# A macaron block on one core: the softmax bias and the low part of the attention output move from VectorE to GpSimd

## The chip, the cores and the metric

The kernel runs on one core of a Trainium2 chip. The metric is the device time of one execution in microseconds (us). The kernel before takes 2157.68 us, the median of three runs (2157.03 to 2161.99). In what follows PE is TensorE, DVE is VectorE, ACT is ScalarE, POOL is GpSimd, and SP is SyncE, which here does nothing but issue DMAs.

## The reference

The input is `x`, 8 sequences of 512 tokens with 512 channels, float32, so 4096 tokens. Three layers follow each other:

```python
x = x + 0.5 * ffn(layernorm(x), w_gate_up, w_proj)     # layer A
x = x + attention(layernorm(x), Wq, Wk, Wv, Wo)        # layer B
x = x + 0.5 * ffn(layernorm(x), w_gate_up, w_proj)     # layer C

# ffn: weights made ternary in groups of 64
gate, up = split(x @ ternary(w_gate_up).T)             # 2048 + 2048 columns
h = silu(gate) * up
y = rms_norm(h) @ ternary(w_proj).T

# attention: 32 heads of 16 channels, a window of 128 keys
q, k, v = x @ Wq.T, x @ Wk.T, x @ Wv.T
scores = q k^T / 4 against the own block of 128 keys and the one before it, masked
out = softmax(scores) @ v ;  return out @ Wo.T
```

## The kernel before, in words

The 4096 tokens are 32 blocks (`NB`) of 128 tokens, one token to a partition. Every value that goes into a matmul as a moving or fixed operand with float32 accuracy is split in two float16 parts: a high part, which ACT writes as a rounded copy, and a low part, the difference of the value and its high part. Each pair is multiplied part by part.

After a start in which the weights are quantised and transposed, each engine runs its own copy of one loop `for step in range(STEPS): step_of(step)`. There is no scheduler: the order on an engine is the order in which `step_of` is written for that engine, and each engine is held back by semaphores alone. A block takes 8 steps for each of its stages, and constants (`UP_A`, `SCORES`, `SPLIT_O`, ...) say at which step a stage of block b takes place (`block_at(step, offset)` for what happens once per block, `group_at` for the eight groups of four heads). In the middle of the kernel the stages of several blocks lie in one another, so that every step holds one quarter of a feed-forward layer and one group of attention heads. I number the steps by step mod 8 and call them steps 0 to 7:

- Every step, on PE: the scores of one group into `ps_s` (L953), the gate and up products of one quarter of A or C into `ps_g` and `ps_u` (L919), the down products of the quarter before (L964), and the product of probabilities and values of an earlier group into `ps_o` (L976). Steps 0 to 3 hold quarters of A, steps 4 to 7 quarters of C.
- Step 0 ends on PE with the sum of squares of C (L936) and the Q projection, step 1 with K, step 3 with V, step 4 with the sum of squares of A, and step 7 with the projection by `Wo` (L942 into `ps_m`, from `ot`).
- Every step, on DVE: masked scores and their row maxima (L773, four heads), `exp_bias` from the maxima (L834, 128x4), the low part of the probabilities of the group before (L747), `hid` (gate, L756, and up, L762), and the low part of the hidden values (`h_lo`, L747). In the even steps `normalise_o` also reads `ps_o`, sums, and writes a quarter of `o_norm` (L783 to L788). PE writes the next pair of groups into the same `ps_o` only after that (semaphore `d_on`).
- Every step, on ACT: `tanh` of the gate (L525), the four exponentials of the group (L618), `h_hi` (L521), the squares of `hid` (L635), and the high part of the probabilities (L641).
- On POOL: the running sum of the squares (L492, with two folds, L496 and L499, after the fourth quarter), the low parts of the three normalised inputs `xh` (L460, steps 6, 7 and 2), and the inverse roots and normalised inputs `xhat` (L451, L455, in steps 1, 4 and 6).

In step 6 the last quarter of `o_norm` of a block is made. ACT then writes its high part into `oh` (L521), DVE the low part (L747), SP issues the transposing DMA `ot<-oh` (`SPLIT_O`), and PE reads `ot` at the end of step 7 (`WO_AT`). The first block of each sequence has no block before it, so its scores are 128x128 instead of 128x256 and its probabilities half as large; that holds for 8 of the 32 blocks.

## Time and profile before

| | before |
|---|---|
| median of three runs | 2157.68 us |
| the profiled execution | 2157.68 us, its span 2155.9 us |
| PE busy | 1957.3 us, 91% |
| DVE busy | 1691.1 us, 78% |
| ACT busy | 1391.6 us, 65% |
| POOL busy | 803.5 us, 37% |
| all DMA queues | 103 GB/s on average |

The span is the time from the first to the last instruction that the profiler recorded; 1.8 us of the execution lie around it. Busy times are unions of an engine's instructions, and a matmul's end is modelled, so the number that tells something on PE is the time in which it sat idle and for whom. A wait for several semaphores is put down to the one that came last.

### The profile page before, as it was taken

The page shows a single profiled execution, that of the slowest core. Times are in us where ns is not written, and L with a number is a line of the kernel's source. Part 1 is how long each engine was busy: PE and PEld are TensorE (multiplying, and loading weights), DVE is VectorE, ACT ScalarE, POOL GpSimd, SP SyncE. Part 2 cuts the span into 40 slices and gives each one's busy share as a digit, 9 for nine tenths or more (in the row PEclk, how much of TensorE's full clock was granted, in tenths as well). Part 3 has the DMA queues.
Part 4 walks back from the last instruction along what each step waited for, and adds up shares of the span by engine and source line. Part 5 has one row for each costly group of instructions (what it writes and reads, how often), then busy time and mean ns, then how long its engine had stood idle before and what let it go on. Part 6 is the DMA issues. An engine that isn't in the chain of part 4 may idle for free. (4 is left out here: it accounts for less than half of the span.)

```text
span 2155.9 us, 61838 instructions
## 1 busy us (share of the span) xinstructions
PE 1957.3 (91%) x24960; PEld 1435.5 (67%) x24960; DVE 1691.1 (78%) x4411; ACT 1391.6 (65%) x2341; POOL 803.5 (37%) x689
## 2 busy tenths in 40 slices
PE   2448799999999999999999999999999999999777
PEld 1426477777777777776777777776777777777455
DVE  8965688878887888878887888878887888878773
ACT  7735666666666666666666676666666666666562
POOL 0022343434444443434344444334344444433222
PEclk9668899999999999999999999999999999999889
DMA  4223565657665565656656675546666576546651
GB/s 167 86 89 55 99 114 110 110 87 119 103 105 104 95 122 110 107 92 114 109 100 104 94 124 110 106 92 115 106 103 102 94 124 112 106 84 114 113 100 20
DMA packets 759837, 222.15 MB, mean 103 GB/s; under 512 B 744704, under 2 KB 744704, under 8 KB 759040
## 3 DMA queue, kind: packets, MB, share of 16 engines
q1 hardware_dynamic: 759552, 218.20, 56.1%
q8 instruction: 197, 3.23, 0.6%
q14 instruction: 88, 0.72, 0.1%
HBM read 25.17 MB, written 8.39 MB: 16 GB/s over the span
## 5 line engine op out<-in xcount | busy, mean ns | idle before, releaser
L618 ACT ACTIVATE masked<-masked,exp_bias,exp_scale 128x256 f32<-128x256 f32 (+1 forms) x1024 | 502.2, 562 | 56.0 <-DVE exp_bias L834 54.3
L773 DVE CUSTOM_DVE_ANT_0 masked<-ps_s,mask 128x256 f32<-128x256 f32 (+1 forms) x1024 | 338.2, 386 | 191.6 <-PE ps_s L953 190.7
L521 ACT ACTIVATE h_hi<-hid 128x512 f16<-128x512 f32 x256 | 160.8, 628 | 263.0 <-DVE hid L762 251.5
L492 POOL TENSOR_TENSOR acc_A<-acc_A,sq 128x512 f32<-128x512 f32 x96 | 126.8, 1321 | 456.8 <-ACT sq L635 449.7
L747 DVE TENSOR_TENSOR h_lo<-hid,h_hi 128x512 f16<-128x512 f32 x256 | 198.2, 774 | 112.7 <-ACT h_hi L521 109.9
L747 DVE TENSOR_TENSOR prob<-masked,prob 128x1024 f16<-128x1024 f32 (+1 forms) x256 | 281.8, 1101 | 5.7 <-ACT prob L641 5.5
L492 POOL TENSOR_TENSOR acc_C<-acc_C,sq 128x512 f32<-128x512 f32 x96 | 122.5, 1276 | 383.2 <-ACT sq L635 383.2
L525 ACT ACTIVATE hid<-ps_g 128x512 f32<-128x512 f32 x256 | 151.2, 591 | 173.2 <-PE ps_g L919 173.1
L919 PE MATMUL ps_g<-xt_C,wgu_t 128*128 128x128 f16 x4096 | 253.9, 221 | 9.2 <-DMA xt_C<-xh 9.2
L919 PE MATMUL ps_g<-xt_A,wgu_t 128*128 128x128 f16 x4096 | 257.8, 222 | 0.5 <-DMA xt_A<-xh 0.5
L919 PEld LDWEIGHTS ps_g<-xt_C,wgu_t 128*128 128x128 bf16 x4096 | 232.3, 99 | 32.4 <-issue 19.4
L919 PEld LDWEIGHTS ps_g<-xt_A,wgu_t 128*128 128x128 bf16 x4096 | 236.6, 100 | 22.9 <-issue 18.5
L919 PE MATMUL ps_u<-xt_C,wgu_t 128*128 128x128 f16 x4096 | 250.4, 219 | 0.0
L919 PE MATMUL ps_u<-xt_A,wgu_t 128*128 128x128 f16 x4096 | 249.7, 219 | 0.0
L641 ACT ACTIVATE prob<-masked 128x1024 f16<-128x1024 f32 (+1 forms) x256 | 239.3, 935 | 0.5
L919 PEld LDWEIGHTS ps_u<-xt_C,wgu_t 128*128 128x128 bf16 x4096 | 234.9, 98 | 0.0
L919 PEld LDWEIGHTS ps_u<-xt_A,wgu_t 128*128 128x128 bf16 x4096 | 234.2, 98 | 0.0
L762 DVE SCALAR_TENSOR_TENSOR hid<-ps_u,h_scale_u,hid 128x512 f32<-128x512 f32 x252 | 188.9, 750 | 56.3 <-DVE hid L756 40.6
L976 PEld LDWEIGHTS ps_o<-v,pt 128*128 128x128 f16 x3584 | 122.8, 96 | 142.5 <-issue 98.8
L976 PE MATMUL ps_o<-v,pt 128*128 128x33 f16 x3584 | 129.9, 178 | 71.4 <-DVE o_norm L788 52.8
L756 DVE SCALAR_TENSOR_TENSOR hid<-hid,ps_g 128x512 f32<-128x512 f32 x256 | 174.1, 680 | 22.6 <-ACT hid L525 22.5
L460 POOL TENSOR_TENSOR xh<-xhat,xh 128x512 f16<-128x512 f32 x96 | 130.3, 1357 | 113.9 <-ACT xh L521 113.9
(150 smaller groups left out, 3189.8 us busy)
## 6 DMA issues: line engine op xcount, KB each, us to landing
stream<-in_L_attn_x_dram SPq DMA_DIRECT2D x32, 256.0 KB, 3.1
pt<-prob SPq DMA_TRANSPOSE x512, 3.2
out_dram<-stream SPq DMA_DIRECT2D x32, 256.0 KB, 2.6
stream<-in_L_ffn_w_gate_up_dram SPq DMA_DIRECT2D x4, 1024.0 KB, 5.7
prob<-in_L_ffn_w_gate_up_dram SPq DMA_DIRECT2D x4, 1024.0 KB, 5.7
stream<-in_L_ffn_w_proj_dram SPq DMA_DIRECT2D x2, 1024.0 KB, 4.8
prob<-in_L_ffn_w_proj_dram SPq DMA_DIRECT2D x2, 1024.0 KB, 4.7
stream<-in_L_attn_Wq_dram SPq DMA_DIRECT2D x1, 1024.0 KB, 5.6
```

Source lines behind the costliest of these rows:

```text
L460: pool.tensor_tensor(out=dst, in0=src, in1=hi, op=ALU.subtract).then_inc(done, 1)
L492: pool.tensor_tensor(out=acc[s][:, :], in0=acc[s][:, :], in1=sq[:, (step - 1) % 2, :], op=ALU.add).then_inc(g_acc[s], 1)
L521: act.activation(dst, src, ACT.Copy, scale=scale).then_inc(done, 1)
L525: act.activation(hid[:, step % 2, :], ps_g[:, :], ACT.Tanh, scale=0.5 * 2.0 ** -XS_LOG2).then_inc(a_tanh[s], 1)
L618: t = act.activation(p, p, ACT.Exp, bias=exp_bias[:, 4 * g + h:4 * g + h + 1], scale=exp_scale[:, 0:1])
L641: act.activation(prob_part(prob[:, g % 2, 0, :, :, :], b), prob_f32(b, g), ACT.Copy).then_inc(a_ph, 1)
L747: dve.tensor_tensor(out=dst, in0=src, in1=hi, op=ALU.subtract).then_inc(done, 1)
L756: dve.scalar_tensor_tensor(out=hid[:, step % 2, :], in0=hid[:, step % 2, :], scalar=1.0, in1=ps_g[:, :], op0=ALU.add, op1=ALU.mult).then_i ...
L762: dve.scalar_tensor_tensor(out=dst, in0=ps_u[:, :], scalar=scale, in1=hid[:, step % 2, :], op0=ALU.mult, op1=ALU.mult).then_inc(d_h[s], 1)
L773: m = dve.tensor_tensor_reduce(masked[:, g % 2, 2 * pair + o, first:2 * P], ps_s[:, o * CH + pair * 2 * P + first:o * CH + (pair + 1) * 2 ...
L919: t = pe.matmul(bank[:, j * P:(j + 1) * P], wgu_t[:, k, at:at + P], xt[s][:, part, k, :], start=(k == 0 and part == 0), stop=(k == KD - 1 ...
L976: t = pe.matmul(ps_o[:, at:at + VW], pt[:, g % 2, part, half, 2 * pair + o, :], v[:, place - 1 + half, hd, 0:VW], start=(n == 0), stop=(n ...
```

## The change

Four things are written otherwise; what is computed is the same.

1. `exp_bias` (256 instructions of 128x4) goes from DVE to POOL; its semaphore `d_bias` is now `g_bias`.
2. The low part of `oh` (32 instructions of 128x512) goes from DVE to POOL, as the last thing of POOL's step; its semaphore `d_ol` is now `g_ol`. ACT makes the high part of `oh` after the exponentials of the step, no longer ahead of them.
3. On POOL the low part of `xh` stands ahead of `exp_bias`, and both ahead of the running sums of squares, behind which `xh` stood.
4. On DVE `normalise_o` comes after the gate (L756) and after the addition of the attention output (L867), and no longer ahead of the two.

```diff
@@ sync
-                    sp.wait_ge(d_ol, b + 1)
+                    sp.wait_ge(g_ol, b + 1)
@@ gpsimd, step_of
                     power(rms_inv["C"], sq_mean["C"], d_sqm["C"], g_rms["C"], b)
+                for s, offset in SPLITS:
+                    b = block_at(step, offset)
+                    if b is not None and (s != "A" or b > 0):
+                        low(xh[:, 1, :], xhat[:, :], xh[:, 0, :], a_xh[s], b + 1, g_xl[s])
+                b, g = group_at(step, SCORES)
+                if b is not None:
+                    pool.wait_ge(d_mx, 16 * b + 2 * g + 2)
+                    need(pool, a_exp, 8 * (b - 1) + g + 1)
+                    pool.tensor_scalar(exp_bias[:, 4 * g:4 * g + 4], row_max[:, 4 * g:4 * g + 4], neg_exp_scale[:, 0:1],
+                                       prob_bias[:, 0:1], ALU.mult, ALU.add).then_inc(g_bias, 1)
                 s, bf, c = ffn_at(step - 1)
 ...
-                for s, offset in SPLITS:
-                    b = block_at(step, offset)
-                    if b is not None and (s != "A" or b > 0):
-                        low(xh[:, 1, :], xhat[:, :], xh[:, 0, :], a_xh[s], b + 1, g_xl[s])
-
                 for s, offset in (("B", XHAT_B), ("C", XHAT_C), ("A", XHAT_A)):
 ...
                         norm_apply(s, b)
+                b = block_at(step, SPLIT_O)
+                if b is not None:
+                    low(oh[:, 1, :], o_norm[:, :], oh[:, 0, :], a_oh, b + 1, g_ol)
@@ scalar, step_of
-                b = block_at(step, SPLIT_O)
-                if b is not None:
-                    need(act, t_o, 16 * b)
-                    copy(oh[:, 0, :], o_norm[:, :], d_on, 4 * b + 4, a_oh)
                 b, g = group_at(step, SCORES)
                 if b is not None:
-                    act.wait_ge(d_bias, 8 * b + g + 1)
+                    act.wait_ge(g_bias, 8 * b + g + 1)
 ...
                     t.then_inc(a_exp, 1)
+                b = block_at(step, SPLIT_O)
+                if b is not None:
+                    need(act, t_o, 16 * b)
+                    copy(oh[:, 0, :], o_norm[:, :], d_on, 4 * b + 4, a_oh)
@@ vector, step_of
                     masked_max(b, g)
-                    dve.wait_ge(d_mx, 16 * b + 2 * g + 2)
-                    need(dve, a_exp, 8 * (b - 1) + g + 1)
-                    dve.tensor_scalar(exp_bias[:, 4 * g:4 * g + 4], row_max[:, 4 * g:4 * g + 4], neg_exp_scale[:, 0:1],
-                                      prob_bias[:, 0:1], ALU.mult, ALU.add).then_inc(d_bias, 1)
 ...
-                b, g = group_at(step, NORM)
-                if b is not None and g % 2:
-                    normalise_o(b, g // 2)
 ...
                                              op0=ALU.mult, op1=ALU.add).then_inc(d_x2, 1)
+                b, g = group_at(step, NORM)
+                if b is not None and g % 2:
+                    normalise_o(b, g // 2)
 ...
-                b = block_at(step, SPLIT_O)
-                if b is not None:
-                    take_lo(oh[:, 1, :], o_norm[:, :], oh[:, 0, :], a_oh, b + 1, d_ol)
```

What stands on POOL from step 5 to step 7 of a block in the middle, before. `rms_inv_A` is step 5, the next four rows are step 6, the last two step 7.

```order
L451 TENSOR_TENSOR rms_inv_A<-sq_mean_A,neg_half 128x1 [waits d_sqm_A]
L492 TENSOR_TENSOR acc_C<-acc_C,sq 128x512 [waits g_acc_C,a_sq_C]
L460 TENSOR_TENSOR xh<-xhat,xh 128x512 [waits a_xh_A]
L451 TENSOR_TENSOR rstd_B<-var_eps_B,neg_half 128x1 [waits d_ve_B]
L455 TENSOR_SCALAR xhat<-stream,mean_var_B,rstd_B 128x512 [waits g_rstd_B,g_xl_A]
L492 TENSOR_TENSOR acc_C<-acc_C,sq 128x512 [waits g_acc_C,a_sq_C]
L460 TENSOR_TENSOR xh<-xhat,xh 128x512 [waits a_xh_B]
```

The same stretch in the changed kernel (its line numbers are its own): step 5 is the first two rows, step 6 the next six, step 7 the last three.

```order
L451 TENSOR_TENSOR rms_inv_A<-sq_mean_A,neg_half 128x1 [waits d_sqm_A]
L496 TENSOR_SCALAR exp_bias<-row_max,neg_exp_scale,prob_bias 128x4 [waits a_exp,d_mx]
L460 TENSOR_TENSOR xh<-xhat,xh 128x512 [waits a_xh_A]
L496 TENSOR_SCALAR exp_bias<-row_max,neg_exp_scale,prob_bias 128x4 [waits a_exp,d_mx]
L504 TENSOR_TENSOR acc_C<-acc_C,sq 128x512 [waits g_acc_C,a_sq_C]
L451 TENSOR_TENSOR rstd_B<-var_eps_B,neg_half 128x1 [waits d_ve_B]
L455 TENSOR_SCALAR xhat<-stream,mean_var_B,rstd_B 128x512 [waits g_rstd_B,g_xl_A]
L460 TENSOR_TENSOR oh<-o_norm,oh 128x512 [waits a_oh]
L460 TENSOR_TENSOR xh<-xhat,xh 128x512 [waits a_xh_B]
L496 TENSOR_SCALAR exp_bias<-row_max,neg_exp_scale,prob_bias 128x4 [waits a_exp,d_mx]
L504 TENSOR_TENSOR acc_C<-acc_C,sq 128x512 [waits g_acc_C,a_sq_C]
```

The low part of `oh` now stands behind the bias, a running sum and the normalisation of B, and the sum stands behind the bias of the step.

DVE in step 6, from the bias on, before (here the first block of a sequence):

```order
L834 TENSOR_SCALAR exp_bias<-row_max,neg_exp_scale,prob_bias 128x4 [waits a_exp,d_mx]
L747 TENSOR_TENSOR prob<-masked,prob 128x512 [waits a_ph,t_pl1]
L783 TENSOR_REDUCE o_sum<-ps_o 128x128 [waits p_pv]
L784 RECIPROCAL row_inv<-ps_o 128x8
L788 TENSOR_TENSOR o_norm<-o_sum,row_inv 128x128 [waits d_ol,d_rinv,d_osum]
L756 SCALAR_TENSOR_TENSOR hid<-hid,ps_g 128x512 [waits a_tanh_C]
L762 SCALAR_TENSOR_TENSOR hid<-ps_u,h_scale_u,hid 128x512 [waits d_gate_C,p_up_C,a_sq_C,d_hl_C]
L747 TENSOR_TENSOR oh<-o_norm,oh 128x512 [waits a_oh]
L747 TENSOR_TENSOR h_lo<-hid,h_hi 128x512 [waits a_hh_C]
```

And in the changed kernel:

```order
L758 TENSOR_TENSOR prob<-masked,prob 128x512 [waits a_ph,t_pl1]
L767 SCALAR_TENSOR_TENSOR hid<-hid,ps_g 128x512 [waits a_tanh_C]
L794 TENSOR_REDUCE o_sum<-ps_o 128x128 [waits p_pv]
L795 RECIPROCAL row_inv<-ps_o 128x8
L799 TENSOR_TENSOR o_norm<-o_sum,row_inv 128x128 [waits g_ol,d_rinv,d_osum]
L773 SCALAR_TENSOR_TENSOR hid<-ps_u,h_scale_u,hid 128x512 [waits d_gate_C,p_up_C,a_sq_C,d_hl_C]
L758 TENSOR_TENSOR h_lo<-hid,h_hi 128x512 [waits a_hh_C]
```

The gate stands between the low part of the probabilities and the normalisation; the bias and the low part of `oh` are gone.

## Rows read from the trace of the kernel before

**Rows 1.** The page: TensorE's granted clock in 40 slices, tenths of full speed.

```profile
PEclk9668899999999999999999999999999999999889
```

**Rows 2.** Busy time by stretch, the middle: us, then each engine, clock, DMA.

```profile
460.00:1900.00 1440.00, 1415.00 (x18410) 1037.47 (x18409) 1165.95 (x3197) 961.78 (x1693) 598.54 (x500) 1.00 0.62 106
```

**Rows 3.** Waits of PE in the same stretch: total us, times, longest.

```profile
PE ps_o L976 <- DVE o_norm L788: 21.1, 18, 1.5
```

**Rows 4.** Timeline, DVE around step 6: start us, duration us, engine, what.

```profile
1032.81 1.44 DVE L747 TENSOR_TENSOR h_lo<-hid,h_hi 128x512 f16<-128x512 f32 x1
...
1034.17 0.41 DVE L773 CUSTOM_DVE_ANT_0 masked<-ps_s,mask 128x256 f32<-128x256 f32 x1
...
1035.66 0.29 DVE L834 TENSOR_SCALAR exp_bias<-row_max,neg_exp_scale,prob_bias 128x4 f32<-128x4 f32 x1
1035.86 1.22 DVE L747 TENSOR_TENSOR prob<-masked,prob 128x1024 f16<-128x1024 f32 x1
...
1037.62 0.29 DVE L788 TENSOR_TENSOR o_norm<-o_sum,row_inv 128x128 f32<-128x128 f32 x1
1037.82 0.68 DVE L756 SCALAR_TENSOR_TENSOR hid<-hid,ps_g 128x512 f32<-128x512 f32 x1
...
1039.37 0.68 DVE L747 TENSOR_TENSOR oh<-o_norm,oh 128x512 f16<-128x512 f32 x1
```

**Rows 5.** Timeline, ACT in step 6.

```profile
1033.20 0.61 ACT L521 ACTIVATE xh<-xhat 128x512 f16<-128x512 f32 x1
...
1038.00 0.63 ACT L521 ACTIVATE oh<-o_norm 128x512 f16<-128x512 f32 x1 [3.71 <-DVE o_norm L788]
1038.54 2.06 ACT L618 ACTIVATE masked<-masked,exp_bias,exp_scale 128x256 f32<-128x256 f32 x4
```

**Rows 6.** Timeline, PE at the ends of steps 6 and 7.

```profile
1038.05 0.55 PE L976 MATMUL ps_o<-v,pt 128*128 128x33 f16 x16 [1.49 <-DVE o_norm L788]
...
1044.58 0.38 PE L942 MATMUL ps_m<-wo_hi,ot 128*128 128x512 f16 x1
```

**Rows 7.** Timeline, POOL in step 6.

```profile
1032.42 1.28 POOL L492 TENSOR_TENSOR acc_C<-acc_C,sq 128x512 f32<-128x512 f32 x1 [5.06 <-ACT sq L635]
...
1035.23 0.55 POOL L451 TENSOR_TENSOR rstd_B<-var_eps_B,neg_half 128x1 f32<-128x1 f32 x1
1035.95 3.07 POOL L455 TENSOR_SCALAR xhat<-stream,mean_var_B,rstd_B 128x512 f32<-128x512 f32 x1 [0.18 <-POOL rstd_B L451]
```

**Rows 8.** DMA issues from 460 to 1900: count, median us to landing.

```profile
ot<-oh SPq DMA_TRANSPOSE x24, 3.6
```

**Rows 9.** Timeline, DVE and POOL side by side in steps 2, 4 and 0.

```profile
1005.00 1.16 POOL L460 TENSOR_TENSOR xh<-xhat,xh 128x512 f16<-128x512 f32 x1 [2.27 <-ACT xh L521]
...
1005.28 0.90 DVE L834 TENSOR_SCALAR exp_bias<-row_max,neg_exp_scale,prob_bias 128x4 f32<-128x4 f32 x1
...
1020.90 2.08 POOL L455 TENSOR_SCALAR xhat<-stream,mean_var_A,rstd_A 128x512 f32<-128x512 f32 x1 [0.18 <-POOL rstd_A L451]
...
1021.17 1.57 DVE L747 TENSOR_TENSOR prob<-masked,prob 128x1024 f16<-128x1024 f32 x1
...
1049.65 1.22 DVE L747 TENSOR_TENSOR prob<-masked,prob 128x1024 f16<-128x1024 f32 x1
1049.70 1.48 POOL L499 TENSOR_TENSOR acc_C<-acc_C 128x128 f32<-128x128 f32 x1
```

**Rows 10.** Groups by form: busy us, mean ns; idle before.

```profile
L499 POOL TENSOR_TENSOR acc_A<-acc_A 128x128 f32<-128x128 f32 x32 | 14.6, 458 | 2.5
...
L451 POOL TENSOR_TENSOR rms_inv_A<-sq_mean_A,neg_half 128x1 f32<-128x1 f32 x32 | 18.0, 562 | 96.2 <-DVE sq_mean_A L794 96.2
```

**Rows 11.** Timeline, the first block of a sequence: low part of `oh`, then PE.

```profile
1160.52 0.68 DVE L747 TENSOR_TENSOR oh<-o_norm,oh 128x512 f16<-128x512 f32 x1
...
1166.00 0.38 PE L942 MATMUL ps_m<-wo_hi,ot 128*128 128x512 f16 x1
```

**Rows 12.** Timeline, PE in step 0: the sum of squares of C.

```profile
1053.30 0.36 PE L936 MATMUL ps_o<-ones,acc_C 128*128 128x1 f32 x2
```

More of the change, by code:

```diff
@@ L214, in macaron @@
         a_exp = sem("a_exp")
-        d_bias = sem("d_bias")
+        g_bias = sem("g_bias")
         a_ph = sem("a_ph")
@@ L225, in macaron @@
         d_pl = sem("d_pl")
-        d_ol = sem("d_ol")
+        g_ol = sem("g_ol")
         d_osum, d_rinv = sem("d_osum"), sem("d_rinv")
@@ L766, in masked_max @@
                 need(dve, d_pl, 8 * b + g - 1)
-                need(dve, d_bias, 8 * (b - 1) + g + 1)
+                need(dve, g_bias, 8 * (b - 1) + g + 1)
                 first = 0 if b % BPS else P
@@ L786, in normalise_o @@
                 dve.wait_ge(d_rinv, 4 * b + ct + 1)
-                need(dve, d_ol, b)
+                need(dve, g_ol, b)
                 dve.tensor_tensor(out=head_view(o_norm[:, ct * P:(ct + 1) * P]), in0=o_sum[:, :, :],
```

## The prediction

> **What bounds the kernel now.** I read the busy times first, by stretch, and then PE's own waits. From 460 to 1900 us PE works 1415.0 of 1440 us [rows 2], at a granted clock of 1.00, which is the 2.4 GHz level [rows 1, 2]. So PE sets the pace there, about 60 us for each of the 24 blocks, and 25 us is all that any relief of another engine can return in this stretch. PE's largest wait there is 21.1 us in 18 waits, all at `ps_o`, for `o_norm` of DVE [rows 3]. The reader is to see that there are 18 and not 24: the six blocks that open a sequence, whose scores and probabilities are half as large, have none.
>
> The timeline shows where it is. In step 6 DVE is behind PE: its maxima begin at 1034.17, `o_norm` begins at 1037.62 and ends at 1037.91, and PE, which sat 1.49 us, goes on at 1038.05 [rows 4, 6]. Then comes the path on which this prediction rests. DVE's low part of `oh` runs from 1039.37 to 1040.05 [rows 4], its transposing DMA lands a median 3.6 us after its issue [rows 8], so at about 1043.7, and PE takes it up at 1044.58 [rows 6]. The cover of that path is 0.9 us. In a block that opens a sequence, the low part ends at 1161.20 and PE comes at 1166.00 [rows 11], a cover of 4.80 - 3.63 = 1.2 us. Since PE has no spare time in which to catch up, each us by which `ot` comes later than the cover allows is a us of the result, 32 times over.
>
> **The change, part by part.** All clock times below are in the block of rows 4 to 7; durations are its own.
>
> *DVE loses the bias.* Its row lasts 0.29 us but the next one starts 0.20 later [rows 4], so that 0.20 us of each step is freed; in some steps more, as at 1005.28 where it took 0.90 [rows 9]. This is worth something only on the way to `o_norm` of step 6. In other steps DVE has time to spare, and in the even ones the gain is less than what the next part costs.
>
> *DVE's `normalise_o` comes 0.68 us later,* behind the gate [rows 4]. Against the 0.20 of the bias in its own step that is 0.5 us later relative to the maxima. Step 6 therefore keeps its wait at `ps_o`; with the port waits below I find PE about 1 us later there. That is not a term of its own, since PE then waits for `ot` anyway, as the sum shows. It would be one if that cover went.
>
> *The bias on POOL.* The trace has no such instruction. Above it lies the 128x1 power with 0.56 us, and near it the 128x128 sum with 0.46 [rows 10]; from below nothing excludes 0.1 us. I take 0.3. What counts is when it may run. The rows show that POOL and DVE keep each other out: a 128x128 sum on POOL begun 0.05 after DVE's low part of the probabilities lasted 1.48 instead of 0.46, ending just after it; DVE's bias begun 0.28 after POOL's `xh` lasted 0.90 instead of 0.29, ending with it [rows 9, 10]; and `h_lo` beside POOL's sum lasted 1.44 [rows 4]. In the changed order the low part of the probabilities is DVE's next instruction behind the maxima in steps 0, 3, 5, 6 and 7, and POOL hears of the maxima only after DVE has begun it. So in these steps the bias ends 1.22 + 0.3 us behind the maxima, and the exponentials start some 1.3 us later than now. In steps 1, 2 and 4 a low part read from PSUM stands between, and the bias costs about 0.3. The price of later exponentials is a later `h_hi` in the odd steps, some 0.7 us. DVE's idle time ahead of step 4 and its additions and statistics in step 5 hide it there; in step 5 it delays ACT's later work, which I need below.
>
> *The low part of `oh` on POOL.* It frees 0.68 us of DVE in step 6, and ACT no longer stands 3.71 us for `o_norm` ahead of its exponentials [rows 5]. But both help what comes after step 6, where PE will be waiting for `ot`. On POOL the instruction is queued behind the bias of step 6, the sum, the root and `xhat` of B. Step by step:
>
> - The maxima of step 6 begin at about 1033.8 instead of 1034.17: 0.2 less for the bias, 0.75 less since `h_lo` of step 5 no longer meets the sum on the port (1.44 against 0.69), and about 0.5 more, because in step 4 the sum, its folds and `xhat` of A now run behind the bias and meet the low parts on DVE. They end at 1035.3.
> - ACT's copy of `xh` in step 6 ended at 1033.81 [rows 5]. It stands behind the exponentials of step 5, which are late, so 1035.0. POOL's low part of `xh`, 1.16 [rows 9], runs 1035.1 to 1036.3, and DVE's probabilities, kept out by it, to 1037.5.
> - Bias to 1037.8. Sum 1.28 [rows 7], to 1039.15. Root 0.55, to 1039.8. `xhat` 2.08 when nothing is in its way (3.07 in this block now, because it met the probabilities) [rows 7, 9], to 1042.05. Low part of `oh`, 1.16 by the same form as `xh`, to 1043.3.
>
> Against 1040.05 that is 3.2 us later; less the cover of 0.9, `ot` holds PE up by 2.3 us, at 1046.9. The ends of this term: if no instruction meets another on the port and the bias takes 0.1, the chain from the maxima is 1.5 + 0.2 + 1.35 + 0.65 + 2.25 + 1.25 = 7.2 us, `oh` is ready at 1041.0 and PE waits nothing. If the bias takes 0.56, one more meeting of 1.2 us falls on this chain and the DMA needs half a us more, it is 4.3.
>
> In a block that opens a sequence the maxima are 0.85 instead of 1.5 us and the probabilities 0.68; the same count brings the low part to about 1163.2 against 1161.20, 2.0 later, less 1.2: 0.8 us.
>
> *The sums behind the bias.* The low parts of `xh` go ahead, and PE has cover for their DMAs. The sum of step 0, now behind the bias, ends 1.6 us later, and its folds with it; PE's sum of squares [rows 12] is then ready about 0.3 us late. Bounds: 0, if the second fold no longer meets the probabilities as it does now (1.48 [rows 9]), and 1. The like in step 4 ends before PE waits for `ot` and is covered by that.
>
> **The sum.** 24 blocks x 2.3 = 55, 8 x 0.8 = 6, 24 x 0.3 = 7: 68 us. The profiled execution took 2157.68 us, its span 2155.9; its time is the median of the runs too, so nothing is to be shifted: 2157.7 + 68 = 2226 us.
>
> **What a rule would make of it.** In rows 9 POOL's `xhat`, 2.08 us, begins 0.27 ahead of the probabilities, and these last 1.57, only 0.35 more than 1.22; they end at 1022.74, before `xhat` does at 1022.98. So `xhat` kept DVE out for about 0.6 us, not for 2.08. The Trainium skill, "SBUF — State Buffer", section "Who interferes with whom", says that whichever starts first has the shared pair of ports for the whole instruction and the other blocks fully. For sums and low parts on POOL this trace agrees (0.90 and 1.48 above), for `xhat` it does not.
>
> **The rivals.**
>
> 1. *Faster.* The mechanism is DVE: it is handed 0.2 us a step and 0.68 in step 6, gets to `o_norm` earlier, and the wait of 21.1 us [rows 3] goes. In the whole kernel that is about 1.1 us x 24 = 27 us, so 2131. For it: that wait is the only one of weight, and DVE is its cause. Against it: the 0.68 of the gate goes in ahead of `o_norm`, and the low part of `oh` behind it. It decides if POOL has `oh` ready before 1040.1, which its queue of 5.8 us behind the maxima excludes unless DVE begins step 6 about a us earlier than I find. 8%.
> 2. *No change.* The bias slips in ahead of the probabilities in nearly all steps, and POOL's chain is the 7.2 us above. Then `ot` just arrives, and 0.1 to 0.2 us a block is left, 2157 to 2164. Against it: DVE needs no semaphore between maxima and probabilities, POOL does. 9%.
> 3. *Slower by more.* `xhat` of A, which now runs behind bias, sum and folds of step 4, from about 1025.3, keeps `h_lo` of step 4 out to its end at 1027.4, not for 0.6 us. DVE is then 1.3 us later through steps 5 and 6, and POOL's chain with it: 32 x 1.3 = 42 us more, 2268. For it: POOL's other instructions do hold DVE to their end. Against it: the row at 1021.17. By the rule above this is what happens. 17%.
>
> The forecast itself has 66%.
>
> **How the numbers follow.** Within 0.3% (6.5 us, about what a measurement of this kernel can tell from none) is rival 2, 9%. Faster by more is rival 1, 8%. Slower by more is the forecast and rival 3, 83%. The term of `ot`, 0 to 4.3 us in 24 blocks and its part in the 8, spans 2158 to 2270 by itself. The range leaves out the faster case, the even one, and the far part of rival 3, and reaches from 2175 to 2275. The forecast's own range is 2185 to 2260.
>
> **What would show it.** In the profile of the changed kernel PE's waits should name the DMA `ot<-oh` or POOL at the head of the `Wo` projection, about 2 us a block and 50 to 65 us in all, beside a wait at `ps_o` for `o_norm` that has not gone but grown. The low part of `oh` on POOL should end 5 or more us behind `o_norm`, where it is 2.1 now (1037.91 to 1040.05). The bias on POOL should have a mean near 1 us, short in steps 1, 2 and 4 and over 1.2 elsewhere; a mean of 0.3 would refute the port step, and a low part of `oh` that starts before `xhat` of B has ended would refute the queue. I am wrong in sign if PE does not wait for `ot` at all, and wrong in size if DVE's maxima of step 6 stand far from where they are against PE.

## The result, and where the profile after puts it

The changed kernel takes 2194.84 us (median of 4 runs, 2193.06 to 2196.77); the kernel before, run beside it, takes 2158.61 us (2157.03 to 2161.99). The ratio is 1.0166, with an interval from 1.0148 to 1.0183: slower by 36 us. That is the forecast direction and inside the forecast range, at a little over half the forecast size (36 of 68 us). The profiled execution took 2195.29 us, its span 2193.5.

The page of the kernel after (busy time by engine, the granted clock that answers to [rows 1]) and two of its groups by form (total us, mean ns of one | idle before):

```profile
PE 1970.5 (90%) x24960; PEld 1433.6 (65%) x24960; DVE 1627.1 (74%) x4123; ACT 1393.5 (64%) x2341; POOL 1014.8 (46%) x977
...
PEclk9668899999999999999999999999999999999889
...
L496 POOL TENSOR_SCALAR exp_bias<-row_max,neg_exp_scale,prob_bias 128x4 f32<-128x4 f32 x256 | 213.2, 833 | 576.0 <-DVE row_max L784 576.0
...
L460 POOL TENSOR_TENSOR oh<-o_norm,oh 128x512 f16<-128x512 f32 x32 | 37.3, 1165 | 4.9 <-ACT oh L532 4.9
```

The busy time of its middle stretch, which answers to [rows 2]:

```profile
460.00:1900.00 1440.00, 1404.16 (x18123) 1020.04 (x18122) 1102.81 (x2932) 949.90 (x1664) 739.15 (x701) 1.00 0.61 105
```

And PE's waits there, which answer to [rows 3] (total us, times, longest):

```profile
PE ps_o L980 <- DVE o_norm L799: 25.8, 30, 1.3
PE ps_m L946 <- DMA ot<-oh: 9.4, 17, 1.8
```

DVE is 64 us less busy than before and POOL 211 us more, and neither number is a number of the result. The result is in the waits: the wait for `o_norm`, which was 21.1 us in 18 waits, is 25.8 in 30, and a second wait, for the DMA of `ot`, has joined it. Of the 25.8, 18.9 in 18 waits are in step 6, where all of the 21.1 were, and 6.8 in 12 waits are new, in step 4. The clock is as before. The named waits grow by 14 us in this stretch, less than the 21 us that the table below gives for its 18 full and 6 other blocks: a wait begins at the modelled end of the matmul before, so it comes out shorter than the time that it costs.

To find the us I took from the trace the time from PE's first score matmul of one step to that of the next, and averaged over the blocks 5 to 29, those that open a sequence apart (a block counts here from its step 6 to the step 5 that follows). In us:

| step | 0 | 1 | 2 | 3 | 4 | 5 | 6 | 7 | block |
|---|---|---|---|---|---|---|---|---|---|
| before | 9.07 | 8.72 | 6.15 | 8.92 | 6.30 | 6.09 | 7.45 | 8.75 | 61.45 |
| after | 9.03 | 8.72 | 6.26 | 8.72 | 6.86 | 6.09 | 7.35 | 9.40 | 62.43 |

So a full block is 1.0 us longer: 0.65 in step 7 and 0.56 in step 4; the others together give 0.2 back, most of it in step 3. A block that opens a sequence is 0.6 longer (57.57 to 58.18, 0.43 of it in step 7 and 0.20 in step 4). 24 x 0.98 + 8 x 0.61 is 28 us. The start gives 8 more: PE comes to the first `Wo` projection at 263.44 instead of 255.64. About 2 us are in the tail.

The timeline of the kernel after (start us, duration us, engine, what; in brackets how long the engine waited, and for whom): the first load for `Wo`, then steps 4 and 6:

```profile
263.44 0.10 PEld L946 LDWEIGHTS ps_m<-wo_hi,ot 128*128 128x128 f16 x1 [4.58 <-DMA ot<-oh]
...
1038.34 0.35 POOL L496 TENSOR_SCALAR exp_bias<-row_max,neg_exp_scale,prob_bias 128x4 f32<-128x4 f32 x1 [5.41 <-DVE row_max L784]
...
1038.65 1.27 POOL L504 TENSOR_TENSOR acc_A<-acc_A,sq 128x512 f32<-128x512 f32 x1
1038.76 2.24 DVE L758 TENSOR_TENSOR prob<-masked,prob 128x1024 f16<-128x1024 f32 x1
...
1042.14 0.29 DVE L799 TENSOR_TENSOR o_norm<-o_sum,row_inv 128x128 f32<-128x128 f32 x1
...
1042.57 0.55 PE L980 MATMUL ps_o<-v,pt 128*128 128x33 f16 x16 [0.57 <-DVE o_norm L799]
1042.82 2.08 POOL L455 TENSOR_SCALAR xhat<-stream,mean_var_A,rstd_A 128x512 f32<-128x512 f32 x1 [0.18 <-POOL rstd_A L451]
...
1043.86 0.69 DVE L758 TENSOR_TENSOR h_lo<-hid,h_hi 128x512 f16<-128x512 f32 x1 [0.76 <-ACT h_hi L532]
...
1051.06 0.42 DVE L784 CUSTOM_DVE_ANT_0 masked<-ps_s,mask 128x256 f32<-128x256 f32 x1
...
1052.11 1.16 POOL L460 TENSOR_TENSOR xh<-xhat,xh 128x512 f16<-128x512 f32 x1 [4.70 <-ACT xh L532]
...
1052.43 1.92 DVE L758 TENSOR_TENSOR prob<-masked,prob 128x1024 f16<-128x1024 f32 x1
...
1053.25 1.31 POOL L496 TENSOR_SCALAR exp_bias<-row_max,neg_exp_scale,prob_bias 128x4 f32<-128x4 f32 x1
...
1054.53 1.27 POOL L504 TENSOR_TENSOR acc_C<-acc_C,sq 128x512 f32<-128x512 f32 x1
...
1055.48 0.46 DVE L799 TENSOR_TENSOR o_norm<-o_sum,row_inv 128x128 f32<-128x128 f32 x1
...
1056.09 0.55 PE L980 MATMUL ps_o<-v,pt 128*128 128x33 f16 x16 [0.90 <-DVE o_norm L799]
...
1056.53 2.08 POOL L455 TENSOR_SCALAR xhat<-stream,mean_var_B,rstd_B 128x512 f32<-128x512 f32 x1 [0.18 <-POOL rstd_B L451]
...
1058.58 1.16 POOL L460 TENSOR_TENSOR oh<-o_norm,oh 128x512 f16<-128x512 f32 x1
...
1059.77 1.23 SPq L352 DMA_TRANSPOSE ot<-oh  x1
...
1063.26 0.39 PE L946 MATMUL ps_m<-wo_hi,ot 128*128 128x512 f16 x1 [0.49 <-DMA ot<-oh]
```

Two chains are to be seen. At 1038.34 is step 4: the bias runs free on POOL, 0.35 us, and lets the running sum begin 0.11 ahead of DVE's low part of the probabilities. That low part lasts 2.24 instead of 1.22, the gate stands between it and `normalise_o`, and PE sits 0.57 for `o_norm`. From 1051.06 on is step 6: the bias, begun beside the probabilities, lasts 1.31; behind it stand the sum, the root and `xhat` of B, and only then the low part of `oh`, at 1058.58, with PE waiting for its DMA at 1063.26. It is the queue of the prediction, link by link, but only 0.49 us late here. SP issues the DMA at 1059.77, 0.03 after the low part ends, so SP's queue has no part in it.

### The profile page after: what moved, and what is told of

Same layout as the page of the kernel before. It is cut to its first block and busy times, and to the rows that moved or that the text cites. A ratio compares the mean times of both kernels' runs of the same rounds, so it can differ in the third digit from the quotient of the medians.

```text
span 2193.5 us, 61838 instructions
## 1 busy us (share of the span) xinstructions
PE 1970.5 (90%) x24960; PEld 1433.6 (65%) x24960; DVE 1627.1 (74%) x4123; ACT 1393.5 (64%) x2341; POOL 1014.8 (46%) x977
## 5 line engine op out<-in xcount | busy, mean ns | idle before, releaser
L496 POOL TENSOR_SCALAR exp_bias<-row_max,neg_exp_scale,prob_bias 128x4 f32<-128x4 f32 x256 | 213.2, 833 | 576.0 <-DVE row_max L784 576.0
L758 DVE TENSOR_TENSOR prob<-masked,prob 128x1024 f16<-128x1024 f32 (+1 forms) x256 | 344.3, 1345 | 12.1 <-ACT prob L652 12.1
L758 DVE TENSOR_TENSOR h_lo<-hid,h_hi 128x512 f16<-128x512 f32 x256 | 178.4, 697 | 164.6 <-ACT h_hi L532 161.8
```

Of the source, the lines that this page charges most:

```text
L496: pool.tensor_scalar(exp_bias[:, 4 * g:4 * g + 4], row_max[:, 4 * g:4 * g + 4], neg_exp_scale[:, 0:1], prob_bias[:, 0:1], ALU.mult, ALU.ad ...
L758: dve.tensor_tensor(out=dst, in0=src, in1=hi, op=ALU.subtract).then_inc(done, 1)
```

## The experiments

Unless something else is said, each is timed in turn with the kernel before, whose medians in the three sets were 2160.4, 2161.1 and 2160.6 us, and intervals are those of the ratio to it. The kernel after was not timed again in these sets; its 2194.84 stands beside a kernel before of 2158.61, 1.8 to 2.5 us under those of the sets. So where a run is compared with the kernel after, two numbers are given: the difference of the medians, and the one with each taken against its own kernel before.

**1. The bias back on DVE,** all else as after: it asks what the bias on POOL costs.

```diff
-                    pool.tensor_scalar(exp_bias..., ALU.mult, ALU.add).then_inc(g_bias, 1)
+                    dve.tensor_scalar(exp_bias..., ALU.mult, ALU.add).then_inc(g_bias, 1)   # behind masked_max
```

> The changed kernel, with exp_bias back on DVE right behind the maxima; the rest of the change stands. Theory (two places: PE's wait at the ps_o of step 4, caused by the running sum meeting DVE on the port behind the bias, and its wait for ot, caused by POOL's queue behind the bias in step 6): both go when the bias goes, since the sum is then done before the maxima end and POOL reaches the low part of oh about 2.5 us earlier. What stays is normalise_o 0.6 us later behind the gate. Against the kernel before I expect +0 to +10 us, so 2158 to 2170. Rival (the queue position of the low part of oh behind xhat is the cause, the bias matters little): 2185 or more.

Measured: 2226.11 us, 1.0296 [1.0272, 1.0321], slower than the change it was taken from by 31 us (29.5 against the own kernels before). A plain miss. PE's waits in the middle:

```profile
PE ps_o L977 <- DVE o_norm L792: 52.6, 46, 1.9
PE ps_m L943 <- DMA ot<-oh: 0.6, 1, 0.6
```

The timeline of a step 6:

```profile
1129.11 1.16 POOL L460 TENSOR_TENSOR xh<-xhat,xh 128x512 f16<-128x512 f32 x1 [6.53 <-ACT xh L525]
...
1130.13 1.40 DVE L838 TENSOR_SCALAR exp_bias<-row_max,neg_exp_scale,prob_bias 128x4 f32<-128x4 f32 x1
1130.24 1.26 POOL L497 TENSOR_TENSOR acc_C<-acc_C,sq 128x512 f32<-128x512 f32 x1
...
1131.44 1.21 DVE L751 TENSOR_TENSOR prob<-masked,prob 128x1024 f16<-128x1024 f32 x1
...
1134.28 0.55 PE L977 MATMUL ps_o<-v,pt 128*128 128x33 f16 x16 [1.83 <-DVE o_norm L792]
...
1135.09 2.91 PE L920 MATMUL ps_g<-xt_C,wgu_t 128*128 128x128 f16 x32
```

And windows of the same place (us, busy us of PE, weight load, DVE, ACT, POOL, then PE's granted clock, the DMA's share and GB/s):

```profile
1134.00:1135.00 1.00, 0.72 (x20) 0.59 (x20) 0.80 (x2) 0.74 (x2) 1.00 (x1) 1.00 1.12 208
...
1136.00:1137.00 1.00, 1.00 (x12) 1.00 (x11) 1.00 (x2) 0.99 (x2) 0.45 (x1) 0.50 0.58 114
...
1141.00:1143.00 2.00, 2.00 (x25) 1.13 (x24) 1.06 (x2) 2.00 (x5) 1.32 (x2) 1.00 0.99 192
```

With the bias gone from POOL, the low part of `xh` is followed at once by the running sum, and DVE's bias, 0.29 us when free [rows 4], is shut out by the end of the one and the whole of the other: 1.40 us, just ahead of the probabilities. The wait at `ps_o` doubles, and the wait for `ot` goes. Two things follow. The `ot` wait is not the price of the low part of `oh` alone; it needs the bias ahead of it in POOL's queue. And with the bias gone what is left on POOL is its new order, which I had priced at 0.3 us a block; experiment 5 takes that order back. The windows show the rest: after PE's wait of 1.83 us its clock falls from 1.00 to 0.50, the 1.2 GHz level, and the group of 32 matmuls at 1135.09 lasts 2.91 us instead of 1.96. In the middle stretch 19 such groups took 18.7 us more than their usual time.

**2. The low part of `oh` back on DVE,** all else as after.

```diff
-                    low(oh[:, 1, :], o_norm[:, :], oh[:, 0, :], a_oh, b + 1, g_ol)          # POOL, last in step 6
+                    take_lo(oh[:, 1, :], o_norm[:, :], oh[:, 0, :], a_oh, b + 1, g_ol)      # DVE, where it was
```

> The changed kernel, with the low part of oh back on DVE at its old place; ACT's copy stays behind the exponentials. Theory: only the wait for ot goes, 0.65 us in each of 24 blocks, so about 16 us less than the changed kernel, 2179; the waits for o_norm of steps 4 and 6 stay at 0.5 and 0.9 us, and the 8 us lost in the first blocks stay. Rival (oh on POOL is the whole cause): 2160 or less.

Measured: 2178.32 us, 1.008 [1.0065, 1.0095]: 16.5 us come back, or 18.3 against the own kernels before (17.9 over instead of 36.2). In the middle PE does not wait for `ot` at all, step 7 is 8.74 as before, and step 4 keeps its 6.87:

```profile
PE ps_o L980 <- DVE o_norm L796: 26.0, 31, 1.3
```

This sizes the `ot` term: 16.5 to 18.3 us, where the sum had 61.

**3. `normalise_o` ahead of the gate again,** all else as after.

```diff
+                if b is not None and g % 2:
+                    normalise_o(b, g // 2)          # behind the low part of the probabilities
...
-                    normalise_o(b, g // 2)          # behind the gate
```

> The changed kernel, with normalise_o back ahead of the gate. Theory (POOL's queue is the wall behind the wait for o_norm): PE's waits for o_norm shrink by about 0.6 us in step 4 and 0.6 in step 6, but ot comes no earlier against the maxima, so the wait for ot grows by most of that: 0 to 8 us less than the changed kernel, 2187 to 2195. Rival (the order on DVE is the cause): all of it comes back, 24 x 1.2 = 29 us less, 2166.

Measured: 2215.53 us, 1.025 [1.0234, 1.0265], 21 us slower than after (19 against the own kernels before); neither theory had that. PE's wait for `ot` stays, 8.9 us in 16 waits in the middle. Its wait for `o_norm` there, all of it in step 6 where the kernel after has 18.9, then the timeline of a step 6:

```profile
PE ps_o L980 <- DVE o_norm L799: 31.9, 18, 1.8
```

```profile
1060.76 1.26 POOL L504 TENSOR_TENSOR acc_C<-acc_C,sq 128x512 f32<-128x512 f32 x1
...
1061.12 1.05 DVE L799 TENSOR_TENSOR o_norm<-o_sum,row_inv 128x128 f32<-128x128 f32 x1
...
1062.32 0.55 PE L980 MATMUL ps_o<-v,pt 128*128 128x33 f16 x16 [1.78 <-DVE o_norm L799]
```

Without the gate in between, `o_norm` itself is due just when POOL's sum has the port: 1.05 us instead of 0.29. So in step 6 of the changed kernel the gate ahead of `o_norm` fills time that DVE would lose on the port. In step 4 the move does cost: 6.39 us here against 6.86. And the clock fell again: 8 of the 18 waits of over 1.7 us were followed by groups at half clock, 12.9 us in the middle.

**4. The bias on POOL alone,** in the kernel before.

```diff
-                    dve.tensor_scalar(exp_bias..., ALU.mult, ALU.add).then_inc(d_bias, 1)
+                    pool.tensor_scalar(exp_bias..., ALU.mult, ALU.add).then_inc(g_bias, 1)  # ahead of the sums
```

> The kernel before with one part of the change alone: exp_bias on POOL, ahead of the sums of squares as in the changed kernel; the low part of xh behind them as before, everything else as before. Theory: the loss of the first blocks (8 us, exponentials that nothing hides while the pipeline fills) comes with this part, and PE's wait for o_norm in step 4 (0.3 to 0.5 us a block) too; the wait for ot does not. So 2158 + 8 + 24 x 0.4 = 2176, within 8 us. Rival (the bias costs nothing by itself, its price is only what queues behind it for oh): 2158 to 2164.

Measured: 2173.22 us, 1.0055 [1.0038, 1.0072]: 12.8 us, with a full block of 61.84 (0.44 more in step 2, 0.12 in step 4) and about 3.4 us more in the start. Its mean on POOL is 819 ns. The expected 2176 within 8 us held, but not its place: the 0.3 to 0.5 us a block were expected in step 4.

**5. The other two parts without the bias,** with POOL's sums where they were before, ahead of the low part of `xh`: what is left of the change is `normalise_o` behind the gate and the low part of `oh` on POOL.

```diff
-                        low(xh[:, 1, :], ...)       # POOL: ahead of the sums
-                    pool.tensor_scalar(exp_bias...)
...
+                        low(xh[:, 1, :], ...)       # POOL: behind the sums
+                    dve.tensor_scalar(exp_bias...)
```

> As the experiment with the bias back on DVE, and POOL's sums of squares back ahead of the low part of xh: what is left of the change is normalise_o behind the gate and the low part of oh on POOL at the end of its step. Theory: the 66 us that the bias on DVE cost against the kernel before came from the sum running right behind xh's low part, where it meets DVE's bias and probabilities in steps 2 and 6, and from the half clock behind waits of 1.8 us. With the sums first that goes; what stays is normalise_o 0.6 us later in step 6, and whatever that does in step 4: 24 x 0.7 = 17 us over before, 2177, between 2165 and 2190. Rival (normalise_o behind the gate made those waits): 2210 or more.

Measured: 2183.39 us, 1.0104 [1.0089, 1.0119]: 22.3 us, inside the expected range, and no group at half clock. Against experiment 1 only POOL's order differs, and that is 43 us, some 19 of them the half clock of experiment 1: the order of POOL's instructions is worth more than the bias. PE waits 36.1 us for `o_norm` and 0.7 for `ot` in the middle. Experiments 4 and 5 together are 12.8 + 22.3 = 35.1 us, and the change is 36.2. That they add up so well is luck, for the places differ: experiment 4 loses most in step 2, so does experiment 5 (0.60 a full block there, the rest in steps 4 and 6), and the change loses 0.11 there and the rest in steps 4 and 7.

**6. The start.** In the kernel after, the bias of the first two blocks is DVE's again.

```diff
-                if b is not None:
+                if b is not None and b >= 2:        # POOL; DVE has the bias of blocks 0 and 1
```

> The changed kernel, with exp_bias on DVE for the first two blocks of 32 and on POOL for the rest. Theory: the first of the blocks are where nothing hides the exponentials, and the changed kernel was 10 us behind after 20 steps; 7 to 10 us of it come back, 2186. Rival (those 10 us come from normalise_o and oh): 2193 or more.

Measured: 2192.88 us, 1.0149 [1.0133, 1.0166]; a miss, only 2 to 4 us back. PE reaches the first `Wo` projection at 258.71 instead of 263.44, but twenty to thirty steps on it is again within 3.5 us of after. At that point the kernel after is some 10 us behind the kernel before, experiment 4 some 3.4, experiment 5 four to five. So the late start is not of the bias alone; it is spread over the parts, and I have not resolved it further.

**7. The bias kept away from the probabilities.** In the kernel after DVE waits for POOL's bias before its low part of the probabilities.

```diff
                     need(dve, t_pl[g % 2], 16 * (4 * b + g // 2))
+                    need(dve, g_bias, min(8 * b + g + 2, 8 * NB))
```

> The changed kernel with one wait more: DVE starts the low part of the probabilities only when POOL's bias is written. So the bias never queues behind it for the port. Theory (port): the bias' mean falls from 0.83 to about 0.35 us, the exponentials start 0.8 us earlier, DVE loses 0.4 to 0.5 us in each step; in step 6 POOL's chain to oh gets 0.9 us shorter and the wait for ot goes, while o_norm comes 0.4 us later: within 10 us of the changed kernel, the wait for ot below 3 us in the middle. Rival (the bias is slow by itself, or its wait is for ACT): its mean stays at 0.8.

Measured: 2344.02 us, 1.0845 [1.0829, 1.0861]. The group of the bias over the whole run, the wait in the middle ahead of DVE's probabilities, and PE's largest there:

```profile
L496 POOL TENSOR_SCALAR exp_bias<-row_max,neg_exp_scale,prob_bias 128x4 f32<-128x4 f32 x256 | 88.8, 347 | 713.5 <-DVE row_max L784 713.5
```

```profile
DVE prob L758 <- issue: 110.1, 131, 3.2
```

```profile
PE ps_o L981 <- DVE o_norm L799: 110.7, 78, 3.2
```

The mean of the bias falls from 833 to 347 ns, and PE's wait for `ot` to 0.5 us: the port explains its length, as argued. But the time is far from expected: DVE now waits 110 us for whatever POOL is at when the maxima are done. (The profile names no releaser for it; the wait for the bias is the only one added there.) Part of the time is clock: of the middle stretch 65 us are at a granted clock of 0.50. A wait that is bound to another engine's queue costs what stands in that queue, not the 0.3 us of the instruction.

**8. The wait of the kernel before, attacked directly.** In the kernel before `normalise_o` goes ahead of the low part of the probabilities.

```diff
+                    normalise_o(b, g // 2)          # ahead of the low part of the probabilities
...
-                    normalise_o(b, g // 2)
```

> The kernel before, with normalise_o one place earlier instead of later: ahead of the low part of the probabilities (1.22 us). Nothing else is changed. Theory (PE's only wait of weight in the middle is for o_norm in step 6, up to 1.5 us): it goes, and nothing takes its place, since the probabilities have 2.8 us of cover in step 6: 2160 - 27 = 2133. Rival (the probabilities, 0.9 us later, or ot, become the wait): 2150 to 2165.

Measured: 2166.04 us, 1.0025 [1.0016, 1.0034], 5 us slower than before. The expected gain did not come. Step 6 is 6.38 instead of 7.45, step 7 is 10.18 instead of 8.75. PE's waits in the middle, then the timeline of SP's queue and DVE in step 6:

```profile
PE ps_g L919 <- DVE hid L756: 14.0, 18, 0.9
PE ps_m L942 <- DMA ot<-oh: 10.1, 15, 1.5
```

```profile
1044.02 1.29 SPq L352 DMA_TRANSPOSE xt_A<-xh  x1
...
1044.13 0.68 DVE L747 TENSOR_TENSOR oh<-o_norm,oh 128x512 f16<-128x512 f32 x1
...
1045.40 2.49 SPq L352 DMA_TRANSPOSE ot<-oh  x1
```

Behind the wait for `o_norm` stand two others: the gate, which DVE still does behind the probabilities, and `ot`, whose low part is ready at 1044.81 but which SP issues at 1045.40, behind the transpose `xt_A`. So rival 1's 27 us would have been paid back, as they were here, even if its wait had gone.

**9. The gate first.** In the kernel before, but for step 6, where DVE does the gate, `normalise_o`, the probabilities, in this order.

```diff
+                if block_at(step, SPLIT_O) is not None:
+                    order = (gate, normalise, low_part_of_probabilities)
+                else:
+                    order = (low_part_of_probabilities, normalise, gate)
```

> The kernel before, in step 6 alone: DVE does the gate, then normalise_o, then the low part of the probabilities. In the run with normalise_o ahead of the probabilities everywhere, PE got past ps_o 1.1 us earlier in step 6 and then waited 0.8 us for the gate and 0.8 for ot. Theory (behind the wait for o_norm stand two more, the gate on DVE and SP's queue, in which ot is issued behind the probabilities' and xt_A's DMAs): the wait for the gate goes, the wait for ot stays, since the probabilities come 1.5 us later and SP issues ot about 1.2 us later: 2155 to 2166, ot's wait over 0.5 us a block. Rival (the gate was all that stood behind): 2145 or less.

Measured: 2173.28 us, 1.006 [1.0043, 1.0078], 13 us slower than before and 7 over the expected range. PE's waits in the middle:

```profile
PE ps_m L953 <- DMA ot<-oh: 18.4, 22, 1.5
PE ps_o L987 <- DVE o_norm L788: 11.1, 18, 1.0
```

The wait for the gate is gone and about half of that for `o_norm` is left. The wait for `ot` has grown: on DVE the low part of `oh` stands behind the probabilities (in one block these begin at 1043.79 and it at 1045.58), and SP issues its DMA at 1047.80, behind that of the probabilities and `xt_A`.

**10. The sum out of the way.** In the kernel before, in step 6 POOL's running sum goes behind the low part of `xh` and `xhat` of B.

```diff
+                sums_last = block_at(step, XHAT_B) is not None
+                if not sums_last:
+                    sums()
...
+                if sums_last:
+                    sums()
```

> The kernel before, in step 6 alone: POOL's running sum comes after xhat of B. Theory (ports): the sum no longer meets h_lo of step 5 (1.44 against 0.69 us), so all of step 6 on DVE, gate, o_norm and low part of oh, comes 0.75 us earlier together and none of them stands behind another: PE's wait at ps_o falls from 1.15 to about 0.4 us a block, 24 x 0.7 = 17 us, 2143, between 2138 and 2152. Rival (ot or the sum itself becomes the wait): 2155 or more.

Measured: 2146.61 us, 0.9937 [0.9922, 0.9951], 14 us faster than before, by moving an instruction that nobody waits for in that step. PE's wait in the middle, then `h_lo` ahead of a step 6 in the timeline, which took 1.44 us beside the sum in [rows 4]:

```profile
PE ps_o L984 <- DVE o_norm L796: 7.6, 18, 0.8
```

```profile
1029.03 0.68 DVE L755 TENSOR_TENSOR h_lo<-hid,h_hi 128x512 f16<-128x512 f32 x1
```

With the sum off the port there, DVE comes to its maxima and to `o_norm` earlier. The sum now meets the low part of `oh` instead, which takes 1.45 us at 1034.86 where it took 0.68, but PE's wait for `ot` stays at 1.7 us in the middle.

**11 and 12. All together.** 11 is the order of 9, the sum of 10, and SP issuing `xt_A` ahead of the others in its step; 12 also puts ACT's copy of `oh` behind the exponentials.

```diff
+                if b is not None and b > 0:         # SP: ahead of the probabilities' and ot's DMA
+                    normalised_t("A", b, p_up["A"], 8 * b)
...
+                    copy(oh[:, 0, :], o_norm[:, :], d_on, 4 * b + 4, a_oh)    # 12 only: ACT, behind the exponentials
```

> Both of the last two, and SP issues xt_A ahead of the probabilities' DMAs in step 6, so that ot no longer queues behind it. Theory: PE's wait at ps_o is below 0.4 us, the gate is in time, ot lands about when PE comes: 24 x 1.0 = 24 us less than before, 2136, between 2130 and 2148. Rival (one more wait stands behind, the low part of oh beside the sum on the port): 2150 or more.

> The last one with the one part of the change that should help, ACT's copy of oh behind the exponentials. Theory: h_hi of step 6 comes about 0.7 us earlier and DVE has that much less idle time ahead of step 7; oh is ready 0.5 us later: PE is not waiting for h_hi, so within 5 us of the last one. Rival (oh is on the path by then): 5 to 15 us more.

Measured: 2137.54 us, 0.9891 [0.9877, 0.9906], and 2133.97 us, 0.9884 [0.9867, 0.9901]; the two can't be told apart. Of 12, the busy time of the middle stretch, PE's waits in it, and the timeline of step 6:

```profile
460.00:1900.00 1440.00, 1424.03 (x18475) 1052.97 (x18666) 1174.57 (x3241) 977.10 (x1719) 581.63 (x506) 1.00 0.62 108
```

```profile
PE ps_m L961 <- DMA ot<-oh: 2.9, 9, 0.7
PE ps_o L995 <- DMA pt<-prob: 2.4, 5, 0.6
PE ps_o L995 <- DVE o_norm L796: 0.3, 1, 0.3
```

```profile
1027.01 2.08 POOL L455 TENSOR_SCALAR xhat<-stream,mean_var_B,rstd_B 128x512 f32<-128x512 f32 x1 [0.18 <-POOL rstd_B L451]
...
1027.84 1.21 DVE L755 TENSOR_TENSOR prob<-masked,prob 128x1024 f16<-128x1024 f32 x1
```

The wait of [rows 3] is gone, and what is left is 2.9 us for `ot` and 2.4 for the DMA of the probabilities, for which the kernel before waits 2.6. A full block is 60.24 us instead of 61.45. This kernel beats both: some 27 us under the kernel before and 61 under the changed one, with not one instruction moved to another engine. `xt_A` first and ACT's copy were not run alone on the kernel before, so their own parts in the 27 are not known.

## Why the prediction was right in sign and too large in size

- **What bounds the kernel: held.** PE sets the pace; the `ot` path has a thin cover, and what comes later than it shows at PE. Experiment 2 takes the wait out and gets 16.5 to 18.3 us.
- **The `ot` term: the step that failed most.** Predicted 24 x 2.3 + 8 x 0.8 = 61 us, measured 16.5 to 18.3 by experiment 2, and 0.65 a full block by step 7. Two parts of the working were too long. The first is the lateness of `oh`, 3.2 us in the steps. Counted from PE's scores of step 4, its low part ends 23.4 us on after and 21.3 before, means over the full blocks of 5 to 29: 2.1 later. In the block of the rows it is 1.8: the maxima of step 6 begin 14.85 us behind these scores after and 15.87 before, 1.0 earlier where the steps had 0.4, and the chain from the maxima to the end of `oh` is 8.7 us (1051.06 to 1059.74) where the steps had 9.5. That block was a poor choice for the first of these, since in the mean the maxima are at 14.67 after and 15.36 before. Part of the gain is that `xhat` of A, begun at 1042.82, did not hold `h_lo`, free at 1043.86. The second part is the DMA, which lands a median 3.2 us after its issue in the middle, where [rows 8] has 3.6. Together 2.1 - 0.9 - 0.4 = 0.8 us in the mean, against the 0.65 measured. The cover of 0.9 us was right; the lateness set against it was added up from a chain of links, and an error of 1 us in 9 was half of the term.
- **Step 4: a step that failed the other way.** "The like in step 4 ends before PE waits for `ot` and is covered by that", the prediction said of the sum of step 4. The running sum, begun just behind the free bias, met the probabilities (2.24 us), and with the gate ahead of `normalise_o` PE sat for `o_norm` in step 4 itself: 0.56 us a full block by the table, 13 us. The missed rows were in hand: [rows 9] shows such a meeting, and I looked only for PE's waits of before and for those of step 6. Experiment 3 confirms that the gate is needed for it (6.39 without).
- **The start: not looked at.** 8 us there, at PE's first `Wo` projection, come from none of my terms, since I worked only with the steady block. Experiment 6 brought back 2 to 4 us of them; the cause of the rest stays open.
- **PE's sum of squares in step 0: 24 x 0.3 predicted, nothing found** (9.03 after, 9.07 before): the lower bound was right.
- **`o_norm` in step 6 about 1 us later: wrong.** Step 6 is 0.10 shorter, not longer, and its wait 18.9 us instead of 21.1; DVE's earlier start pays for the gate. The wait at `ps_o` grew in all, as forecast, but by what step 4 added.
- **The bias on POOL: the mechanism held, and is shown.** Free it lasts 0.35, behind the probabilities 1.31, in the mean 833 ns (near 1 us forecast); experiment 7 brings the mean to 347 by keeping the two apart. Two of the eight places were wrong: in the middle it is 0.35 in steps 1, 4 and 7 and 1.1 to 1.2 in the others, where the forecast had it short in step 2 and long in step 7.
- **What would show it.** PE's waits do name the DMA of `ot`, but 9.4 us in the middle and 19.0 in the whole run, not 50 to 65; the low part of `oh` ends 3.8 us behind `o_norm` (1055.94 to 1059.74), not 5 or more.
- **The rivals.** Rival 1 (faster) fails as forecast on POOL's queue, and experiment 8 adds that the wait it lives on has two others behind it. Rival 2 (no change) wanted the bias ahead of the probabilities nearly everywhere and a chain of 7.2 us; it was long in five of eight steps, and the chain was 8.7. Its 0.1 to 0.2 us a block lie nearer to the 0.65 of `ot` than my 2.3, but 36 us is far from it. Rival 3 is refuted by `h_lo` at 1043.86.

That the size came out inside the range is in part luck, because errors went both ways: 61 us of `ot` were 16.5 to 18.3, 7 us of step 0 were nothing, and 13 us of step 4, 8 of the start and 2 of the tail were not in the sum. Without these last, `ot` alone (2158.6 + 18.3) would have left the time at about 2177, at the edge of the range.

## What to carry to other kernels

When work moves to an engine with time to spare, price three things and not its busy time: what it is queued behind, what its instructions meet on a shared port, and what it lets start earlier beside a third engine's critical instruction. Work the whole period and the start, since the wait that grows need not be where the wait of before was. And ask of a wait what stands behind it before you pay for removing it: the new orders on DVE in experiments 8 and 9 lost 5 and 13 us by themselves, and the order of 9 is part of the kernels that gained 23 and 27.

## What the runs showed of the hardware

**The port, by who is first.** A POOL instruction and a DVE instruction with two operands in SBUF, or DVE's bias, shut each other out (the gate, which reads one operand from PSUM, is not held: 0.67 to 0.69 us in all its 256 instructions, before and after), and the size of the one that comes second does not protect it: a bias of 128 x 4 goes from 0.35 to 1.31 us on POOL, and on DVE from 0.29 to 1.40, and `o_norm` from 0.29 to 1.05. "Issue order, not op shape, decides who blocks," says the Trainium skill, "SBUF — State Buffer", section "Who interferes with whom"; these rows agree. They do not for the length of the hold by `xhat`. Begun on POOL at 1027.01 (experiment 12), with 2.08 us to run, it did not touch the probabilities that DVE began 0.83 later, 1.21 us long; nor did the one at 1042.82 touch `h_lo` 1.04 later, and in the kernel after all 57 `h_lo` that begin during an `xhat`, 0.83 us or more behind its start, take 0.69 at most. With [rows 9], where it held for some 0.6 us, this is the third case in which it let go long before its end, while sums and low parts of the same 128 x 512 held nearly to theirs. Why `xhat` differs, no run here shows.

**The clock.** In the kernel after one wait of PE in the middle is as long as 1.77 us, and no group of matmuls slows. In experiment 1 there are 18 waits of over 1.7 us, and after 12 of them the granted clock was 0.50 for about 3 us; in experiment 3 it was 8 of 18. So the length of the wait alone does not decide, but some 13 to 19 us of these kernels' time was clock and not wait. A wait that grows from 1.3 to 1.8 us can cost more than the 0.5 us by which it grew.
